# First half's accumulator turned and multiplied inside the mixer's last slots, and the first FFN blocks in another order

### Which function is being tuned?

```python
# q = table-driven quantisation of x
x = x + mixer(q)      # in-projection, conv, chunked scan, gate, norm by group (8 groups), out-projection
# the adapter layer
u = x @ W.T + b + 2.0 * (x @ A[adapter]) @ B[adapter]          # 512 -> 512, rank 16, own adapter for each sequence
# the FFN with routing
inter = u @ c1_w.T @ c2_w.T                                    # 512 -> 16 -> 1792
idx = argmax of each block of 32 neurons                       # 56 neurons of 1792 for each token
h = relu(w1[idx] @ u); out = h @ w2t[idx]
x = x + out
```

### What was edited?

The first half's four accumulator tiles, complete since that half's last group, are turned inside the two draining slots (half == 2), into banks X and G. After the last output and square-sum products TensorE turns two adapter blocks and does two of the first half's four base products, and only then waits for the scaling of the second half, whose tiles are turned into O0 to O3. The first half's base products now stand in G, T, Y, X and the second half's in O0 to O3. At the start of the FFN the first tile's router input no longer waits for the second half's routing vector, `neurons` of the first block comes ahead of the second block's `router`, its result is masked ahead of the weight splits, and two of the first tile's steps change places on VectorE and TensorE.

```diff
@@ -234,6 +234,11 @@
         pX, pG, pT, pY = ps["X"], ps["G"], ps["T"], ps["Y"]
         y_banks = (pT, pY)
         pO = [ps[f"O{j}"] for j in range(HT)]
+        acc_bank = [pX, pG, pX, pG] + pO
+        lora_bank = [pY, pX, pO[0], pO[1]]
+        hidden_bank = [pO[2], pO[3]]
+        base = [[pG, pT, pY, pX], pO]
+        vector_bank = [pT, pY]
 
 
...
@@ -570,9 +575,13 @@
             lookup(PIECES - 2, 0)
             lookup(PIECES - 1, 1, midway=first_steps)
 
+            def turn_acc(t):
+                for k in range(K):
+                    mm = pe.transpose(acc_bank[t][:, k * P:(k + 1) * P], acc[:, t, k * P:(k + 1) * P], ident[:, :])
+                mm.then_inc(e_t, 1)
+
             def group(g, half):
...
@@ -690,6 +699,11 @@
                             b_proj()
                         if lag1:
                             turn_x()
+                        if not own:
+                            pe.wait_ge(conv_done, 2 * CTILES)
+                            turn_acc(0)
+                            pe.wait_ge(gate_done, 2 * CTILES)
+                            turn_acc(1)
                         if own:
                             c_proj()
                         if first:
@@ -702,6 +716,10 @@
                             x_projection()
                         if lag2:
                             out_products()
+                        if not own:
+                            for t in (2, 3):
+                                pe.wait_ge(e_tl, t - 1)
+                                turn_acc(t)
                         if own:
                             gate_projection()
                             if first:
@@ -732,25 +750,10 @@
             run_groups(pe, group)
 
 
-            pe.wait_ge(evac_done, 2 * GROUPS)
-            base = [pO, [pX, pG, pT, pY]]
-            pe.wait_ge(lora_in, 16 * LQ)
-            pe.wait_ge(wll_done, 1)
-            for t in range(TILES):
-                bank = (pX, pG)[t % 2]
-                if t >= 2:
-                    pe.wait_ge(e_tl, t - 1)
+            def turn_lora(q):
                 for k in range(K):
-                    mm = pe.transpose(bank[:, k * P:(k + 1) * P], acc[:, t, k * P:(k + 1) * P], ident[:, :])
-                mm.then_inc(e_t, 1)
-                if t % 2:
-
-                    q, bank = t // 2, (pT, pY)[(t // 2) % 2]
-                    if q >= 2:
-                        pe.wait_ge(e_lal, q - 1)
-                    for k in range(K):
-                        mm = pe.transpose(bank[:, k * P:(k + 1) * P], lg[:, q, k * P:(k + 1) * P], ident[:, :])
-                    mm.then_inc(e_la, 1)
+                    mm = pe.transpose(lora_bank[q][:, k * P:(k + 1) * P], lg[:, q, k * P:(k + 1) * P], ident[:, :])
+                mm.then_inc(e_la, 1)
 
             def linear(h, o):
@@ -772,30 +775,45 @@
                                        lg[:, q, HID + o * P:HID + (o + 1) * P], hm[:, q, :], start=False, stop=(q % 2 == 1))
                     mm.then_inc(e_u, 1)
 
+            pe.wait_ge(lora_in, 16 * LQ)
+            pe.wait_ge(y2_done, 2 * CTILES)
+            turn_lora(0)
+            pe.wait_ge(e_tl, 3)
+            turn_lora(1)
+            pe.wait_ge(wll_done, 1)
             pe.wait_ge(e_tl, HT)
-            for o in range(K):
-                linear(0, o)
+            linear(0, 0)
+            pe.wait_ge(var_read, 2 * GROUPS)
+            linear(0, 1)
+            pe.wait_ge(evac_done, 2 * GROUPS)
+            for t in range(HT, TILES):
+                turn_acc(t)
+            pe.wait_ge(e_lal, 1)
+            linear(0, 2)
+            for q in (2, 3):
+                pe.wait_ge(e_tl, HT + q - 1)
+                turn_lora(q)
+            pe.wait_ge(e_lal, 2)
+            linear(0, 3)
+            pe.wait_ge(e_tl, TILES - 1)
+            adapters_first(0)
+            pe.wait_ge(e_tl, TILES)
             pe.wait_ge(e_lal, LQ)
-            pe.wait_ge(e_tl, TILES)
-            for h in range(2):
-                adapters_first(h)
-            for o in (2, 3):
-                linear(1, o)
+            adapters_first(1)
+            linear(1, 0)
+            linear(1, 1)
             adapters_second(0)
+            linear(1, 2)
             pe.wait_ge(e_hm, 2)
-            for o in (0, 1):
-                linear(1, o)
+            linear(1, 3)
             adapters_second(1)
             for h in range(2):
 
                 tok = slice(h * HALF, (h + 1) * HALF)
                 pe.wait_ge(e_ul, K * (h + 1))
-                three(pO[h][0:RANK, :], [(c1h[:, k, :], c1l[:, k, :], xh[:, k, tok], xl[:, k, tok])
-                                         for k in range(K)]).then_inc(e_v, 1)
-
+                three(vector_bank[h][0:RANK, :], [(c1h[:, k, :], c1l[:, k, :], xh[:, k, tok], xl[:, k, tok])
+                                                  for k in range(K)]).then_inc(e_v, 1)
             pe.wait_ge(c2l_done, 1)
-            pe.wait_ge(e_vc, 2)
-            pe.wait_ge(sl_done, K)
 
 
             def router(n, c):
@@ -836,20 +854,28 @@
                 if first:
                     pe.wait_ge(f_vt, 1)
                     router(0, 0)
-                router(n + 1, 1)
-                if not first:
+                    pe.wait_ge(e_vc, 2)
+                    pe.wait_ge(sl_done, K)
+                    pe.wait_ge(f_ut, 1)
+                    neurons(0, 0)
+                    router(1, 1)
+                else:
+                    router(n + 1, 1)
                     turn_h(n - 1, 1)
-                pe.wait_ge(f_ut, t + 1)
-                neurons(n, 0)
-                if not first:
+                    pe.wait_ge(f_ut, t + 1)
+                    neurons(n, 0)
                     ffn_out(n - 1, 1, t)
+                if first:
+                    turn_h(n, 0)
+                    neurons(n + 1, 1)
                 if not last:
                     pe.wait_ge(f_vt, t + 2)
                     router(n + 2, 0)
-                turn_h(n, 0)
-                neurons(n + 1, 1)
                 if first:
                     pe.wait_ge(sl_done, 2 * K)
+                else:
+                    turn_h(n, 0)
+                    neurons(n + 1, 1)
                 ffn_out(n, 0, t)
 
...
@@ -1008,6 +1034,9 @@
                         take_turned_x()
                     if lag1:
                         out_weights()
+                    if not own:
+                        turned_acc_high(0)
+                        turned_acc_high(1)
                     if own:
                         act.wait_ge(raw_in[(s + 1) % 2], 16 * (g * PAIRS + (s + 1) // 2 + 1))
@@ -1046,27 +1075,36 @@
                         if not (first and s < 2):
                             act.wait_ge(gacc_done, n - 1)
                         nc.scalar.activation(gsq[:, :], gg[:, b1, :], ACT.Square).then_inc(gsq_done, 1)
+                    if not own:
+                        turned_acc_high(2)
+                        turned_acc_high(3)
                     if is_at(g, GROUPS) and s == 4:
                         act.wait_ge(lin_in, 16)
                         high_part(wlh[:, :, :], wl[:, :, :]).then_inc(wlh_done, 1)
 
+            def turned_acc_high(t):
+                act.wait_ge(e_t, t + 1)
+                high_part(xh[:, :, t * P:(t + 1) * P],
+                          acc_bank[t][:, :].rearrange("p (k c) -> p k c", k=K)).then_inc(e_th, 1)
+
+            def turned_lora_high(q):
+                act.wait_ge(e_la, q + 1)
+                high_part(lah[:, q, :, :].rearrange("p k c -> p (k c)"), lora_bank[q][:, :]).then_inc(e_lah, 1)
+
             run_groups(act, group)
-
-            weights_at_rest(act)
 
             def split_high(i):
                 act.wait_ge(stage_in[i % 2], 16 * (i // 2 + 1))
                 dst = w1h[:, i, :] if i < K else w2h[:, :, :].rearrange("p m n -> p (m n)")[:, (i - K) * FF:(i - K + 1) * FF]
                 high_part(dst, stage[:, i % 2, :]).then_inc(sh_done, 1)
 
-            for t in range(TILES):
-                act.wait_ge(e_t, t + 1)
-                high_part(xh[:, :, t * P:(t + 1) * P],
-                          (pX, pG)[t % 2][:, :].rearrange("p (k c) -> p k c", k=K)).then_inc(e_th, 1)
-                if t % 2:
-                    q = t // 2
-                    act.wait_ge(e_la, q + 1)
-                    high_part(lah[:, q, :, :].rearrange("p k c -> p (k c)"), (pT, pY)[q % 2][:, :]).then_inc(e_lah, 1)
+            turned_lora_high(0)
+            turned_lora_high(1)
+            for t in range(HT, TILES):
+                turned_acc_high(t)
+            turned_lora_high(2)
+            turned_lora_high(3)
+            weights_at_rest(act)
             split_high(0)
             act.wait_ge(c2_in, 48)
...
@@ -1075,22 +1113,12 @@
                 tok = slice(h * HALF, (h + 1) * HALF)
                 act.wait_ge(e_u, K * (h + 1))
                 for o in range(K):
-                    bank = (pO, (pX, pG, pT, pY))[h][o]
+                    bank = base[h][o]
```

(88 more changed lines are left out.)

### Where does the old version spend its time?

One profiled execution on the slowest core, in us unless ns is written; L12 is line 12 of the kernel. 1 busy time (PEld: TensorE's weight loads), 2 busy tenths in 40 slices (PEclk: granted clock), 3 DMA queues, 4 the chain that ended last, 5 costly groups with the idle time before them and its releaser, 6 DMA issues.

```text
span 1792.0 us, 35674 instructions
## 1 busy us (share of the span) xinstructions
PE 1717.4 (96%) x13120; PEld 1353.3 (76%) x13120; DVE 1419.1 (79%) x1884; ACT 1095.7 (61%) x1612; POOL 566.1 (32%) x420
## 2 busy tenths in 40 slices
PE   6898999999999999999999999999999999889998
PEld 3446777778787878777777777787878787668887
DVE  5997878878887888888888888888878888567764
ACT  6874566666766666667676666667666666431111
POOL 0001323343434343444344433434343434200000
PEclk9998999999999999999999999999999999899999
DMA  7321333333324243333344433323242433230000
GB/s 171 84 60 48 114 123 107 101 107 95 109 93 126 88 137 101 99 106 100 101 132 129 130 103 97 106 94 110 93 130 89 131 103 97 73 117 12 12 12 18
DMA packets 100255, 172.69 MB, mean 96 GB/s; under 512 B 15152, under 2 KB 48176, under 8 KB 99936
## 3 DMA queue, kind: packets, MB, share of 16 engines
q1 hardware_dynamic: 99616, 169.73, 30.6%
q0 software_dynamic: 576, 2.10, 0.4%
HBM read 152.37 MB, written 2.62 MB: 86 GB/s over the span
## 4 chain that ended last, share of the span: by engine, by line
PE 73%; DVE 16%; ACT 5%; issue 5%; DMA 1%; SPq 0%; POOL 0%; DVEq 0%; ACTq 0%; POOLq 0%
PE ps_O L518 7%; PE ps_O L522 7%; PE ps_O L519 7%; PE ps_X L518 7%; PE ps_X L522 6%; PE ps_X L519 6%; PE ps_G L522 5%; PE ps_G L518 5%; PE ps_G L519 5%; PE ps_T L644 3%; DVE xc L1308 3%; DVE fall L1377 2%; PE ps_T L621 2%; DVE acc L1355 2%; DVE gl L1141 2%
## 5 line engine op out<-in xcount | busy, mean ns | idle before, releaser
L470 POOL TENSOR_TENSOR wl_<-wraw,wh 128x512 fp32r<-128x512 f32 x256 | 354.8, 1407 | 386.5 <-ACT wh L867 386.5
L484 POOL TENSOR_TENSOR gacc<-gacc,gsq 128x512 f32<-128x512 f32 x112 | 167.4, 1495 | 519.5 <-ACT gsq L1048 519.5
L1308 DVE SCALAR_TENSOR_TENSOR xc<-ps_X,wo,xc 128x496 f32<-128x496 f32 (+2 forms) x384 | 273.6, 713 | 17.7 <-ACT xc L1005 4.9
L518 PE MATMUL ps_X<-xh,wh 128*128 128x512 f32 x512 | 216.2, 422 | 15.0 <-DVE xc L1308 15.0
L518 PE MATMUL ps_G<-xh,wh 128*128 128x512 f32 x512 | 210.2, 410 | 0.0
L518 PE MATMUL ps_O<-woh,gh 128*128 128x512 f32 x512 | 205.7, 402 | 0.8
L522 PE MATMUL ps_X<-xh,wl_ 128*128 128x512 f32 x512 | 204.6, 400 | 0.0
L522 PE MATMUL ps_O<-woh,gl 128*128 128x512 f32 x512 | 201.3, 393 | 2.7 <-DMA bd<-sco 1.8
L519 PE MATMUL ps_X<-xl,wh 128*128 128x512 f32 x512 | 203.7, 398 | 0.0
L519 PE MATMUL ps_O<-wol,gh 128*128 128x512 f32 x512 | 202.3, 395 | 0.0
L522 PE MATMUL ps_G<-xh,wl_ 128*128 128x512 f32 x512 | 202.0, 395 | 0.0
(11 more groups left out here) (307 smaller groups left out, 3824.8 us busy)
## 6 DMA issues: line engine op xcount, KB each, us to landing
wraw<-in_w_raw SPq DMA_DIRECT2D x130, 512.0 KB, 3.8
wo<-in_w_out SPq DMA_DIRECT2D x130, 259.5 KB, 3.9
da_rows<-row_store SPq DMA_DIRECT2D x256, 64.0 KB, 2.0
bd<-sco SPq DMA_DIRECT2D x256, 64.0 KB, 2.0
wbc<-in_w_bc SPq DMA_DIRECT2D x17, 517.0 KB, 6.2
xr<-in_x_cols SPq DMA_DIRECT2D x32, 256.0 KB, 6.8
stage<-in_w SPq DMA_DIRECT2D x4, 896.0 KB, 5.2
stage<-in_w2t SPq DMA_DIRECT2D x4, 896.0 KB, 4.6
```

Source lines behind the costliest of these rows:

```text
L470: nc.gpsimd.tensor_tensor(wl_[:, b1, cols], wraw[:, b1, cols], wh[:, b1, cols].bitcast(F32), ALU.subtract).then_inc(wl_done, 1)
L484: nc.gpsimd.tensor_tensor(gacc[:, :], gacc[:, :], src, ALU.add).then_inc(gacc_done, 1)
L518: pe.matmul(dst, sh, mh, start=(start and i == 0), stop=False)
L1308: ins = nc.vector.scalar_tensor_tensor(out=d[:, :, k:], in0=src[:, :, :L - k], scalar=w[:, CK - 1 - k:CK - k], in1=d[:, :, k:], op0=ALU.mu ...
```

### What were the times without the change?

| | us |
|---|---|
| median of 3 runs | 1785.16 |
| lowest and highest | 1780.87, 1787.03 |
| profiled execution, its own time | 1793.78 |
| span of the profile | 1792.0 |
| TensorE busy | 1717.4 (96%) |
| VectorE busy | 1419.1 (79%) |
| ScalarE busy | 1095.7 (61%) |
| GpSimd busy | 566.1 (32%) |
| TensorE's share of the chain that ended last | 73% |
| VectorE's share of that chain | 16% |

### What happened to the run time?

The kernel needs nearly the same time, 0.39% less.

| | kernel before | changed kernel |
|---|---|---|
| median | 1784.6 us (16 runs) | 1777.72 us (16 runs) |
| lowest and highest | 1780.75, 1787.03 | 1773.99, 1779.41 |
| ratio to before | 1 | 0.9961, 95% interval 0.9951 to 0.9970 |
| profiled execution | 1793.78 us, span 1792.0 | 1778.23 us, span 1776.5 |

The change takes 6.9 us off, 0.39%. The two spans differ by 15.5 us, more than twice that. The first turn of x in the draining slots stands at 1531.82 in the profile of before and at 1523.57 in the profile after, so 8.25 us of the difference arose in code that the change does not touch. Later profiles of two kernels with the same code up to that point have the turn at 1523.96 and at 1527.12: the profile of before was simply a slow execution up there. From here on times are therefore counted from that first turn of x, called T.

The account below looks back on a forecast made before the run. TensorE was taken to set the time through the mixer and FFN loop, waiting at the seam between. 9.7 us gained up to the adapters' end less 2.5 at the FFN start, about 7 us, gave 1778 us, range 1772 to 1785.

Parts of the forecast that it names:

- 9.7 us gained up to the end of the adapter layer: Mixer's end through adapters: waits gone 5.9 us, turns 2.8 us by the clock, last output products perhaps 1 us.
- 2.5 us given back at the start of the FFN: Start of the FFN: the reordering costs 2 to 3 us, entered in the sum as 2.5.
- The waits vanish: Mixer's end: TensorE's waits of 1.79 us for turned x and 4.11 us for accumulator scaling both vanish, 5.9 us.
- The turns save 2.8 us by the clock: Mixer's end: with no long pause the clock stays up, so turns from 1548.3 to about 1554 save 2.8 us.
- the last output products perhaps 1 us: End of the adapters: last output products, which wait for splits of the turned blocks, save perhaps 1 us.
- The start of the FFN gives back 2 to 3 us: First output block: starts at half clock, 21 matmuls at about 0.2 us more for some, costing 2 to 3 us.
- forecast some 8: Start of the FFN: TensorE's waits of 3.16 and 3.23 us gather into one of some 8 us before first output block.
- VectorE's work is the same in another order: Start of the FFN: VectorE's nearly unbroken queue, ending in the low part at 1620.82, keeps the same work, reordered.
- The strongest way to the slower side: Start of the FFN: first neurons at half clock stop VectorE, weight loads slip, about 1791 us; chance of slower 0.06.

### Why was the prediction right in size, and where it was not?

The forecast was 1778 us, from 9.7 us gained up to the end of the adapter layer less 2.5 us given back at the start of the FFN. The time is 1777.72 us against 1784.6, ratio 0.9961 (0.9951 to 0.9970). The mechanism was right on both sides, but every term had another size than forecast, and it is partly luck that the sum came out this closely.

**The main cause.** Work of the first half that did not need the last group's sum was moved into TensorE's waits at the mixer's end. From the draining slots' first turn of x to the first routing-vector product it takes 49.27 us, before 59.94: 10.67 us less. Of these, 4.62 us are waits that are gone (6.28 us of standing still to 1.66) and 6.05 us are busy time, as TensorE's granted clock over that stretch was 1.00 instead of 0.89. With the start of the FFN put back to the old order and only this part of the change left, the kernel took 0.9939 of the time before (0.9919 to 0.9959), and the profile from that turn of x to the end was 10.7 us shorter. So this part makes more than the whole gain.

**The waits vanish (forecast 5.9 us).** They did for the most part: 4.62 us. The wait for the turned x kept 0.92 us, since two turned tiles are shorter than it, and the fourth tile's turn got a new one of 0.73 us for VectorE's split.

**The turns save 2.8 us by the clock, and the last output products perhaps 1 us.** Right in kind, too small in size. With the waits taken out, the twelve turns took 8.64 us before and 5.37 in the changed kernel, 3.3 us less. The products of the last two slots up to the square sums took 9.01 us before and 6.31 after, 2.7 us less: the first twelve of the output products had also run at half clock, at 0.43 us each instead of 0.23, and the forecast put this at 1 us. That term is the one that was mis-sized most; it made up for the waits.

That TensorE had lost its clock by standing still was tested. With 23 matmuls whose result nobody reads in the old kernel's two waits, and no useful work moved, the clock was granted in full, 1.00 up to the routing vectors. But this saved only 3.02 us there by the profile (about 2 us by the timed runs), and not the 6 that the change gets back in busy time: in the old order the output products then waited 0.58 us for VectorE, and the turns 0.72, 0.38 and 0.38 us for their banks, which VectorE's splits free. So the clock alone is worth half as much as it is together with the new order, in which the turns are spread between products, over more banks, and their splits run behind other matmuls. The remaining 7.65 us (10.67 less 3.02) come with the moved work. About 6.3 of them can be read off: filled with useless products the two waits still cost their 5.9 us, and the waits for VectorE 2.06 us, where the changed kernel stands still for 1.66 us in all. The other 1.3 us were not traced further.

The Trainium skill bears on it (TensorE: Matmul & The Clock Gate, "What's actually happening" and "HAM oscillation — how this bites in real kernels"): the throttled level is the default and activity releases it, so work behind a long idle time starts at 1.2 of 2.4 GHz. With TensorE kept busy the trace agrees: granted clock 1.00 in place of 0.50 behind the same two waits.

**The start of the FFN gives back 2 to 3 us.** Right in sign, short in size: 3.45 us (203.66 us from the routing vectors to the end, 200.21 with the old order there). The half clock behind a long wait was there as forecast. TensorE waits 9.98 us (forecast some 8), and the stretch from the start of the first output block to the next turn takes 7.75 us, at a granted clock of 0.66; with TensorE kept busy through the wait it takes 5.17 us, at 1.00. The old order does not have all of these 2.58 us to lose: there the same stretch takes 6.21 us at full clock, of which TensorE waits 0.78 us at its end for VectorE's masking of the next block. So the difference between the orders is 1.54 us here. The old order has a half clock too, at the first block's neurons behind its first wait (0.50 over 4 us), but VectorE has work without a break there, and its queue decides when the output block can start.

**VectorE's work is the same in another order.** This step failed, and it holds the other half of the cost: the low part of the hidden values, VectorE's share of their split, which the first output block needs, is ready 1.83 us later, counted from the first routing-vector product. VectorE's work is the same, but the order sets when the staging buffers come free. In the old order the splits of weight pieces 4 and 5 (counted from 0) stand 7 us apart, so the loads of pieces 6 and 7 follow one after the other; in the new one they stand back to back and both loads are under way at once. The profile's view of the staging tile says so, with the start of the two issues and their time to landing. Old start of the FFN, then the changed kernel:

```profile
L435 SPq DMA_DIRECT2D stage<-in_w2t x2: 327/328/328, 1584.4 to 1591.5; - x2
...
DMA to landing us min/median/max: 4.6/4.7/4.7
```

```profile
L435 SPq DMA_DIRECT2D stage<-in_w2t x2: 328/328/328, 1590.1 to 1592.1; - x2
...
DMA to landing us min/median/max: 4.8/5.9/6.9
```

The last piece lands 6.9 us after its issue, ScalarE splits it late, and VectorE stops 1.55 us in front of it with everything else of the tile behind; these are 1.55 of the 1.83 us. In the two other profiles with the new order the longer of the two landings is 6.2 and 5.7 us and the stop 0.88 and 0.44 us; in the three with the old order it is at most 4.8 us, and there is no stop. The Trainium skill says of transfers in general that they ultimately run on the same 16 DMA engines and interleave (DMA: Bandwidth & Descriptors, "Issuing engines are not separate DMA queues"); the two landing times agree with it.

**The strongest way to the slower side** was that the first neurons would run at half clock and hold VectorE up. It did not come: in the changed kernel TensorE had the full clock from 1582 to 1594, and VectorE lost only some 0.2 us ahead of its masking of the first block.

Ahead of the FFN the forecast was too small (9.7 us against 10.67), and what the FFN gives back was too small too (2.5 against 3.45). The two misses cancel, which is why the total was met this closely.

### What carries over to other kernels?

Look behind each wait of TensorE for the granted clock. Here the two waits of 1.79 and 4.11 us cost their own length and some 6 us by the half clock behind them. But see which engine takes over the pace before you halve the durations there. Fill such waits first with work whose inputs are ready anyway, and spread short turns between long products so that their splits run behind other work. When an order is changed, follow the buffers that each step frees: the same work on an engine can start its transfers in a bunch, and gathering waits of 3.16 and 3.23 us into one of 9.98 us cost more in clock here than the shorter ones did.

### What was not expected of the hardware?

The same wait does not always cost the clock. Near the kernel's end TensorE waits 2.26 us ahead of the last output block, in the same code in each kernel. Stretches for PE in the last block, in the kernel before, in the changed one, and in the kernel before with its earlier waits filled:

```profile
1780.00:1782.00 2.00, 0.00 (x0) 1.00 0.00 0
1782.00:1784.00 2.00, 1.94 (x6) 0.69 0.00 0
1784.00:1786.00 2.00, 2.00 (x6) 0.50 0.00 0
```

```profile
1764.40:1766.40 2.00, 0.00 (x0) 1.00 0.00 0
1766.40:1768.40 2.00, 1.93 (x6) 0.74 0.00 0
1768.40:1770.40 2.00, 2.00 (x6) 0.50 0.00 0
```

```profile
1772.30:1774.30 2.00, 0.00 (x0) 1.00 0.00 0
1774.30:1776.30 2.00, 1.94 (x8) 1.00 0.00 0
1776.30:1778.30 2.00, 2.00 (x10) 1.00 0.00 0
```

In five of the six profiles the clock falls to half behind this wait; in the third shown it stays up, and the span then ends 1.5 us sooner. Nothing in these kernels differs there. Why it stayed up is open. So a single profile can hold a clock drop that another execution does not have; a difference of this size is put down to a change only where the stretch itself was altered.
